# Attention and a gated feed-forward on one core: new orders of the steps, and PV in four column tiles

### What does this kernel compute?

```python
n, s, e = x.shape                      # 4, 2048, 256
def proj(W, b):
    y = jnp.einsum('nse,fe->nsf', x, W) + b
    return y.reshape(n, s, h, d).transpose(0, 2, 1, 3)
Q, K, V = proj(Wq, bq), proj(Wk, bk), proj(Wv, bv)
scores = jnp.einsum('nqhd,nkhd->nhqk', Q, K) * scale
...
attn = jax.nn.softmax(scores, axis=-1)
out = jnp.einsum('nhql,nlhd->nqhd', attn, V)
...
x = _layernorm(x + attention(x))
x_prev = jnp.concatenate([jnp.zeros((B, 1, C), x.dtype), x[:, :-1, :]], axis=1)
xr = mu_r * x + (1.0 - mu_r) * x_prev
xk = mu_k * x + (1.0 - mu_k) * x_prev
r = jax.nn.sigmoid(xr @ W_r.T)
k_act = jnp.square(jax.nn.relu(xk @ W_k.T))
x = _layernorm(x + r * (k_act @ W_v.T))
```

### What was edited?

PV takes each 64 columns of exponentials as two pieces of 32, so that the pieces go to four column tiles of 128x32 in place of two of 128x64; 128 matmuls a slice in place of 64. The calls of all engines are put in another order. On TensorE the output projection stands ahead of the key projection, the transpose of x1 in its own slice's step, and the feed-forward's gate and value behind the row scores. VectorE mixes a slice one step earlier, key and gate apart. In the first steps (`fills`) value stands ahead of the row scores, and the transpose of the maxima stands behind the next step's query. Step 31 takes no gate and no value of its feed-forward; step 32 (`drains`) does them, and the whole feed-forward of the following slice, around the last output projection. SyncE loads x of slice 1 ahead of the v weights, and v ahead of the stores of y.

```diff
@@ SyncE
+            load_x(1)
             load_w("wv", wv_loaded)
             sp.dma_start(bv_row[:, :], ...)
-            load_x(1)
...
                 if p < SLICES:
                     spread(p, 0, q_taken)
+                if 0 <= t < SLICES - 1:
+                    load_v(t + 1)
                 if 0 <= t - 4:
                     store_y(t - 4)
                 if p < SLICES:
                     spread(p, 1, k_taken)
-                if 0 <= t + 1 < SLICES:
-                    load_v(t + 1)
+                if p < SLICES and t < 3:
+                    store_v(p)
                 if 0 <= r < SLICES:
                     spread_maxima(r)
-                if p < SLICES:
+                if t == -1:
+                    load_v(0)
+                if p < SLICES and t >= 3:
                     store_v(p)
@@ TensorE
                 for u in range(HALF):
-                    for b in range(2):
-                        first = u * SIDE
-                        mm = nc.tensor.matmul(s_ps[b * SIDE:(b + 1) * SIDE, first:first + SIDES * WIDE],
-                                              probs[:, u % TILES, u // TILES * 2 + b, :], vp[a % 2][:, u, b, :],
-                                              start=True, stop=True)
+                    for q in range(P // ROWS):
+                        first, (b, part) = u * SIDE, divmod(q, SIDE // ROWS)
+                        mm = nc.tensor.matmul(s_ps[q * ROWS:(q + 1) * ROWS, first:first + SIDES * WIDE],
+                                              probs[:, u % TILES, u // TILES * 2 + b, part * ROWS:(part + 1) * ROWS],
+                                              vp[a % 2][:, u, b, :], start=True, stop=True)
...
+                p, r, c, o, m, n = t + 2, t + 1, t, t - 1, t - 2, t - 3
...
+                finishes, mixes, feeds = 0 <= o < SLICES, 0 <= m < SLICES, 0 <= n < SLICES
+                fills, drains = t < 3, t == SLICES
-                if 0 <= o - 1 < SLICES:
-                    turn_x1(o - 1)
                 if projects:
                     query(p)
+                if attends and t <= 3:
+                    turn_maxima(c)
                 if finishes:
...
                     turn_attention(o)
+                if drains:
+                    feed_gate(n - 1)
                 if attends:
                     score_columns(c)
+                if finishes:
+                    project_o(o)
+                if drains:
+                    feed_value(n - 1)
+                    feed_key(n)
+                    feed_gate(n)
+                    feed_value(n)
                 if projects:
                     key(p)
-                if finishes:
-                    project_o(o)
                 if attends:
...
                     weigh(c)
-                if feeds:
+                if projects and fills:
...
+                    value(p, 0)
+                    value(p, 1)
+                if feeds and not drains:
                     feed_key(n)
-                    feed_gate(n)
+                if finishes:
+                    turn_x1(o)
                 if ranks:
                     score_rows(r)
-                if projects:
...
-                    value(p)
-                if feeds:
-                    feed_value(n, 0)
-                if ranks:
+                if feeds and t != SLICES - 1 and not drains:
+                    feed_gate(n)
+                if projects and not fills:
+                    value(p, 0)
+                if ranks and not fills:
                     turn_maxima(r)
-                if feeds:
-                    feed_value(n, 1)
+                if projects and not fills:
+                    value(p, 1)
+                if feeds and t != SLICES - 1 and not drains:
+                    feed_value(n)
@@ VectorE (ScalarE and GpSimd are ordered to match)
-                if 0 <= n - 1 < SLICES:
-                    take_vv(n - 1)
-                if feeds:
-                    mix(n)
                 if ranks:
                     group(r, 0, qp)
                     group(r, 1, kp)
...
                 if finishes:
                     take_o(o)
+                if drains:
+                    take_vv(n - 1)
+                    take_vv(n)
                 if attends:
                     take_attention(c)
+                if projects and fills:
+                    take_v(p)
                 if ranks:
                     maximum(r)
-                if projects:
+                if mixes:
+                    mix_key(m)
+                if projects and not fills:
                     take_v(p)
+                if mixes:
+                    mix_gate(m)
+                if feeds and t != SLICES - 1 and not drains:
+                    take_vv(n)
```

More of the change, by code:

```diff
@@ L308, in key, with value @@
                 columns_by(bank_b, xt[a % 2], of_wqk(1), k_ready)
[L310 to L313, removed]
+            def value(a, half):
+                if half == 0:
+                    pe.wait_ge(kk_taken, between(a - 4))
+                    pe.wait_ge(q_taken, 2 * (a + 1))
+                rows_by(bank_a, xt[a % 2], "wv", v_ready, (half,))
             def scores(a, stationary, moving, ready):
@@ L379, in feed_gate, with feed_value @@
                 rows_by(bank_b, xr, "wr", r_ready)
[L381 to L385, removed]
+            def feed_value(n):
+                pe.wait_ge(kact_ready, n + 1)
+                pe.wait_ge(r_taken, n + 1)
+                rows_by(bank_b, k_act, "wvv", vv_ready)
             pe.wait_ge(wqk_loaded, N_WQK_DMAS * DMA)
@@ L389, in _ @@
             for t in range(-2, LAST):
-                p, r, c, o, n = t + 2, t + 1, t, t - 1, t - 3
+                p, r, c, o, m, n = t + 2, t + 1, t, t - 1, t - 2, t - 3
                 projects, ranks, attends = p < SLICES, 0 <= r < SLICES, 0 <= c < SLICES
-                finishes, feeds = 0 <= o < SLICES, 0 <= n < SLICES
-                if 0 <= o - 1 < SLICES:
-                    turn_x1(o - 1)
+                finishes, mixes, feeds = 0 <= o < SLICES, 0 <= m < SLICES, 0 <= n < SLICES
+                fills, drains = t < 3, t == SLICES
                 if projects:
                     query(p)
+                if attends and t <= 3:
+                    turn_maxima(c)
                 if finishes:
@@ L411, in _ @@
                     weigh(c)
-                if feeds:
+                if projects and fills:
+                    if p == 0:
+                        pe.wait_ge(wv_loaded, N_WV_DMAS * DMA)
+                    value(p, 0)
+                    value(p, 1)
+                if feeds and not drains:
                     feed_key(n)
-                    feed_gate(n)
+                if finishes:
+                    turn_x1(o)
                 if ranks:
                     score_rows(r)
-                if projects:
-                    if p == 0:
-                        pe.wait_ge(wv_loaded, N_WV_DMAS * DMA)
-                    value(p)
-                if feeds:
-                    feed_value(n, 0)
-                if ranks:
+                if feeds and t != SLICES - 1 and not drains:
[3 more added lines that the diff above has]
+                if ranks and not fills:
                     turn_maxima(r)
-                if feeds:
-                    feed_value(n, 1)
+                if projects and not fills:
+                    value(p, 1)
+                if feeds and t != SLICES - 1 and not drains:
+                    feed_value(n)
         @block.scalar
@@ L493, in _ @@
             for t in range(-2, LAST):
-                p, r, c, o, n = t + 2, t + 1, t, t - 1, t - 3
+                p, r, c, o, m, n = t + 2, t + 1, t, t - 1, t - 2, t - 3
                 projects, ranks, attends = p < SLICES, 0 <= r < SLICES, 0 <= c < SLICES
-                finishes, feeds = 0 <= o < SLICES, 0 <= n < SLICES
-                if 0 <= o - 1 < SLICES:
-                    take_x1_t(o - 1)
+                finishes, mixes, feeds = 0 <= o < SLICES, 0 <= m < SLICES, 0 <= n < SLICES
+                fills, drains = t < 3, t == SLICES
                 if projects:
                     take_projection(p, 0, bank_a, q_ready, q_taken)
+                if attends and t <= 3:
+                    take_maxima(c)
                 if finishes:
                     take_attention_t(o)
+                if drains:
+                    take_r(n - 1)
+                    take_kk(n)
+                    take_r(n)
+                    norm1(o)
+                    take_x1_t(o)
                 if attends:
                     exp(c)
+                if 0 <= n - 1 < SLICES:
+                    norm2(n - 1)
                 if projects:
                     take_projection(p, 1, bank_b, k_ready, k_taken)
-                if 0 <= n - 1 < SLICES:
-                    norm2(n - 1)
-                if finishes:
+                if finishes and not drains:
                     norm1(o)
-                if feeds:
+                if feeds and not drains:
                     take_kk(n)
```

(34 more changed lines are left out.)

### Where does the old version spend its time?

How to read it: one execution, slowest core, us unless ns; L and a number is a source line. 1 busy time by engine, 2 the same in 40 slices (tenths; PEclk the granted TensorE clock), 3 DMA queues, 4 the chain that set the end, 5 groups by cost and what they waited for, 6 DMA issues and landing times.

```text
span 679.0 us, 28394 instructions
## 1 busy us (share of the span) xinstructions
PE 619.6 (91%) x12320; PEld 528.6 (78%) x12320; DVE 394.5 (58%) x816; ACT 262.6 (39%) x482; POOL 213.2 (31%) x395
## 2 busy tenths in 40 slices
PE   4687799999999999999999999999999999997753
PEld 3566678888888888888888788888888888876542
DVE  3434347666666666776665556766656666675441
ACT  1122344443344444434433344444434444433211
POOL 0001123333332333233333243333333233334331
PEclk9997999999999999999999999999999999999878
DMA  8543434444444545444454444444544455432001
GB/s 232 125 100 62 97 89 102 88 108 105 101 89 91 111 107 111 106 93 99 109 108 85 81 105 108 108 87 106 107 98 90 92 111 111 90 69 41 15 16 31
DMA packets 199579, 64.24 MB, mean 95 GB/s; under 512 B 144160, under 2 KB 186656, under 8 KB 199456
## 3 DMA queue, kind: packets, MB, share of 16 engines
q1 hardware_dynamic: 199136, 61.39, 42.3%
q10 hardware_dynamic: 320, 1.05, 0.6%
HBM read 27.27 MB, written 16.78 MB: 65 GB/s over the span
## 4 chain that ended last, share of the span: by engine, by line
PE 86%; issue 4%; SPq 3%; DVE 2%; DMA 2%; ACT 1%; POOL 1%; ACTq 0%; POOLq 0%
PE bank_a L280 17%; PE bank_b L272 16%; PE s_ps L322 14%; PE s_ps L350 9%; PE bank_b L280 9%; PE bank_a L272 9%; PE bank_c L272 7%; PE bank_c L293 4%; SPq L193 1%; SPq L213 1%; DMA bv_row<-bv 1%; ACT probs L446 1%; PE bank_d L336 1%; DMA qp<-max_t 1%; DVE xk L576 0%
## 5 line engine op out<-in xcount | busy, mean ns | idle before, releaser
L537 DVE TENSOR_REDUCE maxima<-s_ps 128x32 f32<-128x2048 f32 x32 | 73.3, 2292 | 126.2 <-PE s_ps L322 126.2
L652 POOL TENSOR_SCALAR var_eps<-mean_var 128x2 f32<-128x2 f32 x64 | 18.0, 281 | 195.5 <-issue 191.8
L446 ACT ACTIVATE probs<-s_ps 128x2048 f32<-128x2048 f32 x32 | 60.2, 1882 | 35.7 <-PE s_ps L322 35.7
L280 PE MATMUL bank_a<-xk,wkk_sb 128*128 128x256 f32 x256 | 67.0, 407 | 7.1 <-DVE xk L576 7.1
L280 PE MATMUL bank_a<-xt,wqk_by_parity 128*128 128x256 f32 x256 | 63.3, 391 | 10.1 <-DVE b_col L609 8.3
L350 PEld LDWEIGHTS s_ps<-vp,probs 128*64 128x64 f32 x2048 | 62.5, 138 | 11.3 <-issue 11.0
L272 PE MATMUL bank_b<-wvv_sb,k_act 128*128 128x256 f32 x256 | 65.6, 388 | 5.2 <-POOL k_act L680 2.9
L272 PE MATMUL bank_a<-wv_sb,xt 128*128 128x256 f32 x256 | 66.3, 404 | 2.3 <-issue 2.3
L457 ACT ACTIVATE x<-z,shift,rstd 128x256 f32<-128x256 f32 x56 | 30.5, 593 | 97.0 <-POOL shift L657 97.0
L350 PE MATMUL s_ps<-vp,probs 128*64 128x34 f32 x2048 | 66.3, 225 | 0.4
L280 PE MATMUL bank_b<-xt,wqk_by_parity 128*128 128x256 f32 x256 | 65.0, 397 | 0.5 <-issue 0.5
(11 more groups left out here) (64 smaller groups left out, 938.3 us busy)
## 6 DMA issues: line engine op xcount, KB each, us to landing
xt<-x_t SPq DMA_DIRECT2D x32, 256.0 KB
q_raw<-full SPq DMA_DIRECT2D x128, 64.0 KB
k_raw<-full SPq DMA_DIRECT2D x128, 64.0 KB, 3.0
v_dram<-v_sb SPq DMA_DIRECT2D x32, 256.0 KB, 2.2
vp<-v_dram SPq DMA_DIRECT2D x256, 32.0 KB, 2.7
xrow<-x_tok SPq DMA_DIRECT2D x32, 256.0 KB
y_out<-y SPq DMA_DIRECT2D x32, 256.0 KB
qp<-max_t SPq DMA_DIRECT2D x64, 8.0 KB
```

The source lines that it names most:

```text
L280: mm = nc.tensor.matmul(dst[:, f * SLICE:(f + 1) * SLICE], cols_of(c, f), rhs[:, c, :], start=(c == 0), stop=(c == ECH - 1))
L446: nc.scalar.activation(probs[:, :, :, :].rearrange("p i g n -> p (i g n)"), s_ps[:, :], ACT.Exp).then_inc(exp_done, 1)
L537: nc.vector.tensor_reduce(maxima[:, :, :], s_ps[:, :].rearrange("p (i g n) -> p i g n", i=TILES, g=IN_TILE), AX.X, ALU.max).then_inc(max_d ...
L652: nc.gpsimd.tensor_scalar(ve[:, :], mv[:, :, 1], EPS, None, ALU.add).then_inc(ready, 1)
```

### How fast was the old version?

| | before |
|---|---|
| time, median of 3 runs | 679.61 us (673.37 to 684.22) |
| the profiled execution's own time | 680.84 us |
| its span | 679.0 us |
| TensorE matmul busy (PE) | 619.6 us, 91% |
| TensorE weight load busy (PEld) | 528.6 us, 78% |
| VectorE busy (DVE) | 394.5 us, 58% |
| ScalarE busy (ACT) | 262.6 us, 39% |
| GpSimd busy (POOL) | 213.2 us, 31% |
| mean granted TensorE clock | 0.977 |

### Did it help?

The kernel now needs 4.1% more time.

The kernel became slower: 711.18 us, the median of 4 runs (699.86 to 713.78), against 678.48 us before; ratio 1.041, 95% interval 1.021 to 1.062. The profiled execution took 713.78 us, the longest of the four, so its span grew by more (33.0 us) than the 28 us of the ratio.

A forecast was written before the change was run, and what follows sets the result against it. The prediction took TensorE's own work to bound the middle, with idle TensorE in the drain and a loss at the start: 680 - 14 (PV) - 10 (drain) + 2 (fill) = 658 us, range 644 to 674 us.

The forecast's parts named there:

- in the middle only TensorE's own work counts: Middle of the run: TensorE, busy 475.7 of 480 us at clock 1.00, sets the time, one step every 18.7 us.
- PV falls to 1.53 us a step and saves 14 us: PV in each of 32 steps: 128 pairs near 12 ns replace 64 at 31 ns, 1.99 us becoming 1.53.
- PV was held neither by its stream nor by issue: PV before: 31 ns a pair against the scores' 12 ns, though each scores pair streams 64 columns against PV's 34.
- two tiles taking turns: PV before: two tiles alternating between loading and streaming were said to set the 31 ns a pair.
- The rival that column tiles would not overlap: PV: 128 pairs keep 31 ns, 4 us a step, 64 us more, about 735 us; any slower result had chance 0.08.
- the drain gives 10 us: End of the run: TensorE waits of 2.9 and 3.7 us removed, plus some 3.5 us of slow matmuls.
- The wait that was to stay: End of the run: 3.4 us wait kept, since x1 of the last slice must still be shifted and mixed.
- the fill loses 2 us: Start: the 4.7 us maxima wait returns in three more steps, partly paid by filled attention waits; about 2 us net loss.
- PV without a gain: PV: loads of different column tiles go one after another, saving nothing; the range was said to hold this case.

### Why was the prediction wrong?

**The main cause.** The forecast was 658 us, faster than before; measured were 711.2 us, 4.1% slower. In the kernel after, TensorE runs out of instructions. They come to it in blocks of 256 by DMA, and the blocks came too late: the gaps in which it waited for no engine and no transfer of the program grew from 11.2 to 44.3 us, and from 100 to 600 us every one of more than 0.2 us (25, 36.0 us together) ends at the edge of such a block, 1.3 to 1.5 us behind the landing of a 16-KB packet of the instruction queue. Before, 3 gaps made 3.0 us there. Behind the longer gaps TensorE's clock falls: eight gate matmuls took 3.78 us in place of 1.99 behind a gap of 3.66 us, and the granted clock from 120 to 600 us fell from 1.00 to 0.96. In the two profiles TensorE idles 30.0 us more (gaps 33.1 more, all other waits 3.1 less), PV (the exponentials times v) is busy 21.8 us less, and the rest of its work, the same matmuls, 24.8 us more. That is the 33.0 us by which the span grew.

**It takes both parts of the change.** The new orders with PV in two tiles took 683.3 us (1.0% slower than before), the old orders with PV in four tiles 678.5 us (no difference that can be measured), both together 711.2 (4.1% slower). Four tiles make PV 256 instructions a slice in place of 128 and run them in 1.29 us in place of 1.99. The new orders put two things beside that. The load of v, in packets of 64 bytes, moved from behind the spread of k to ahead of it; put back alone, the kernel took 695.3 us (2.5% slower than before; its interval and that of the whole change overlap). And only 2.35 us of larger matmuls stand between PV and the row scores, where 3.65 us stood; with the gate put back between them, and the maxima's transpose where it does not wait, the gaps from 120 to 600 us fell from 34.8 to 17.7 us, near the level of the old orders with four tiles (17.0), but a new wait for v's copy came with it and the time was 702.3 us, not clearly less. So that both parts are needed is shown; how the loss divides between v's load and the nearness of the bursts is not.

**Instructions or transfers.** With seven eighths of v's load left out the kernel took 685.1 us (0.9% slower than before), and its clock in the middle came back to 1.00, but gaps of 28.5 us in the whole run stayed, about as many as four tiles make in the old orders (26.4). So four tiles are short of instructions by themselves, at a price that eats up PV's gain, and what makes the sum worse than its parts goes away with v's transfers. Whether by the traffic itself, or by what the shorter queue on SyncE lets go earlier, was not told apart. In each of the four gaps over 3 us of the kernel after, 14.4 us together, TensorE entered the block before during v's load, and the packet did not start until 2.9 to 3.0 us behind the load's end. That fits the traffic, but does not prove it.

**The step that failed: that in the middle only TensorE's own work counts.** It was read from 475.7 us busy of 480 and a clock of 1.00. That says that TensorE was supplied in time at the old pace, not by how much. The kernel before showed the limit already: from 60 to 92 us four of its waits were put down to issue, 0.89 to 2.25 us long, and they end at edges of the same blocks. The prediction put them at nothing. The Trainium skill, "Runtime: NRT & Kernel Launch", section "Instruction fetch mechanics", says that an engine's instructions come in blocks of 16 KiB, 256 instructions, fetched by a DMA queue while the block before is worked on, and that the cost at an edge is mostly hidden. The blocks are as the trace shows them (16 more packets for 4096 more instructions); the cost is not hidden here, as 36.0 us at the edges show.

**That PV falls to 1.53 us a step and saves 14 us** had the right direction and was too small: 1.29 us, 10 ns a pair of weight load and matmul, 21.8 us less busy time. That PV was held neither by its stream nor by issue is borne out by the pace of 10 ns; that two tiles taking turns held it fits, but no run parts the number of tiles from the smaller weight load. The rival that column tiles would not overlap, so that each pair keeps its 31 ns (735 us), is refuted by the 10 ns. The Trainium skill, "TensorEngine Tiling (Array Packing)", section "Key Properties", says that different tiles can load weights and multiply in parallel; the trace fits that, with 31 ns a pair in two tiles and 10 ns in four.

**That the drain gives 10 us** was about twice too much. With the new orders and two tiles the stretch from the last row scores to the end took 65.4 us in place of 69.3; for the same work, by an estimate from the rows (some 1.3 us of matmuls moved into it), it gave about 5 us. The wait of the last key projection for its mix is gone (3.68 us), but the last value projection then waits 3.6 us in the kernel after: ScalarE keeps the y of the feed before ahead of the last relu, and takes that relu 3.7 us after the key projection's matmuls. The idle time moved to the next engine in the chain, and the matmuls behind it run at the lower clock again (3.78 us for eight). The wait that was to stay, ahead of the last key projection but one, grew from 3.4 to 4.8 us.

**That the fill loses 2 us** had about the right size for the terms it named, and the sign came out the other way through one that it didn't. With the new orders and two tiles, up to the first feed-forward key TensorE waits 12.2 us for the maxima (5.8 before), in each of the first four steps, and 0.9 us for the attention and v (5.5 before), since value projections fill those waits: 1.8 us more. But its waits put down to issue there went from 7.4 to 2.3 us, and the stretch was 0.7 us shorter.

**The size of the range.** At 644 to 674 us it held PV without a gain and nothing worse. Every term was a saving or loss on TensorE's list of work; none asked what feeds the list.

### What carries over to other kernels?

When a change makes small instructions faster or more numerous, look at what supplies them: count the instructions in the densest few microseconds and look at the waits put down to issue, since every 256 instructions here cost a packet that had to come in time. TensorE at 99% busy showed that its supply kept up, not that it had room. Two changes that are harmless apart (1.0% and none) can cost 4.1% together, so try them apart and together; and where bulk transfers stand beside bursts of small matmuls can be worth something that no list of work shows (with seven eighths of v's load left out, the loss was 0.9%).

### What did the runs show of the hardware?

- A pair of weight load and matmul of 34 columns takes 31 ns in two column tiles of 128x64 and 10 ns in four of 128x32, so twice the instructions took two thirds of the time.
- In the kernel after, TensorE's gaps at block edges from 100 to 600 us end 1.26 to 1.52 us behind the landing of the instruction packet, in long gaps as in short ones.
- With seven eighths of v's packets away, gaps of 22.9 us from 120 to 600 us, none over 1.8 us, left the granted clock at 1.00; in the kernel after 34.8 us of gaps, up to 3.7 us long, left it at 0.96.
- What makes the packet late is not settled. In the kernel after, half of the packets from 100 to 600 us start less than 1.5 us after TensorE enters the block before and a quarter more than 3.5 us after it; the one that ended the gap at 182.73 us started 5 us after, and one ran 6 us behind the block's start at 182.73 us while next to no other transfer was under way (DMA share 0.01 from 182.76 to 188.84 us). Nothing tried here tells what starts a fetch.
